# Quantising the weight a stage earlier, and rounding to eight bits in three passes

## The edit

The weight is loaded by ScalarE's queue at the end of the expert block and quantised there by VectorE, with one TensorE step between; the quantised weight is kept in the shared area through attention. In the eight-bit block the scales' chain is reordered and no longer handles the weight. A value v is rounded by adding and taking away a power-of-two-like lift: ScalarE makes |v| times a constant, and two VectorE passes do the rest. GpSimd has no work in that block, and VectorE scales and adds all five parts. The square root's table is called for before the last attention tile's result. Three buffers of v replace two.

```diff
@@ end of the expert block @@
+            act.dma_start(mem["weight8"].rearrange("p (k d) -> p k d", d=D),
+                          dram["L1_ffn_weight"].rearrange("(k p) d -> p k d", p=P)).then_inc(mem["weight8_in"], 16)
             act.wait_ge(S["u_summed"], 1)
...
             last.then_inc(S["u_summed"], 1)
+            pe.wait_ge(S["w8_most_ready"], 1)
+            nc.tensor.matmul(bank[1][:, 0:P], w8_most[:, 2:3].to_broadcast([P, P]), identity, start=True, stop=True
+                             ).then_inc(S["w8_wide"], 1)
...
             dve.wait_ge(S["z_added"], NT + 2)
+            weight8, w8 = mem["weight8"], mem["w8"]
+            dve.wait_ge(mem["weight8_in"], 16)
+            link(nc.vector.tensor_reduce(w8_most[:, 0:1], weight8, AX, ALU.max))
+            link(nc.vector.tensor_reduce(w8_most[:, 1:2], weight8, AX, ALU.min))
+            nc.vector.scalar_tensor_tensor(out=w8_most[:, 2:3], in0=w8_most[:, 1:2], scalar=-1.0, in1=w8_most[:, 0:1],
+                                           op0=ALU.mult, op1=ALU.max).then_inc(S["w8_most_ready"], 1)
+            dve.wait_ge(S["w8_wide"], 1)
+            link(nc.vector.tensor_reduce(w8_scale[:, 0:1], bank[1][:, 0:P], AX, ALU.max))
+            link(nc.vector.tensor_scalar(mem["w_unscale"][:, 0:1], w8_scale[:, 0:1], 1e-12, 1.0 / FP8_MAX, ALU.max, ALU.mult))
+            link(nc.vector.reciprocal(w8_scale[:, 1:2], mem["w_unscale"][:, 0:1]))
+            link(nc.vector.tensor_scalar(w8_v, weight8, w8_scale[:, 1:2], None, ALU.mult))
+            link(nc.vector.tensor_scalar(w8_lift.bitcast(I32), w8_v.bitcast(I32), 0x7FFFFFFF, None, ALU.bitwise_and))
+            link(nc.vector.tensor_scalar(w8_lift, w8_lift, ROUND_UP, ROUND_LEAST, ALU.mult, ALU.max))
+            link(nc.vector.tensor_tensor(w8_sum, w8_lift, w8_v, ALU.subtract))
+            nc.vector.tensor_tensor(w8, w8_lift, w8_sum, ALU.subtract).then_inc(S["w8_ready"], 1)
+            dve.wait_ge(S["w8_ready"], 1)
@@ attention block @@
-            sp.dma_start(mem["weight8"] ..., dram["L1_ffn_weight"] ...).then_inc(mem["weight8_in"], 16)
...
+            nc.scalar.activation(waited[:, 3:4], mem["ones"][:, 0:1], ACT.Sqrt)
             weighted(NT - 1, 1)
...
-            dve.wait_ge(mem["weight8_in"], 16)
-            link(nc.vector.tensor_reduce(mem["w_extremes"][:, 0:1], mem["weight8"], AX, ALU.max))
-            link(nc.vector.tensor_reduce(mem["w_extremes"][:, 1:2], mem["weight8"], AX, ALU.min))
@@ eight-bit block, ScalarE @@
-            nc.scalar.activation(var, var, ACT.Sqrt).then_inc(S["sd_ready"], 1)
+            nc.scalar.activation(var, var, ACT.Sqrt, bias=eps[:, 0:1], scale=1.0 / D).then_inc(S["sd_ready"], 1)
...
+                act.wait_ge(S["v_ready"], parts[h][-1] + 1)
+                nc.scalar.activation(lift[:, h % SLOTS, width], v[:, h % SLOTS, width], ACT.Abs, scale=ROUND_UP
+                                     ).then_inc(S["lift_ready"], 1)
...
-            scaled(0)
-            scaled(1)
+            for h in range(SLOTS):
+                scaled(h)
             for h in range(LAST + 1):
                 qT_out(h)
-                if h + 2 <= LAST:
-                    scaled(h + 2)
-                if 1 <= h <= HELPED:
-                    scale_result(h - 1)
+                if h + SLOTS <= LAST:
+                    scaled(h + SLOTS)
@@ eight-bit block, TensorE @@
-            for c in range(2):
-                last = nc.tensor.transpose(ps_rows[:, c, :], largest[:, c:c + 1], identity)
-            last.then_inc(S["extremes_out"], 1)
-            pe.wait_ge(S["row_ready"], 1)
-            nc.tensor.matmul(ps_wide, ones[0:1, :], largest_row[0:1], start=True, stop=True).then_inc(S["extremes_out"], 1)
+            nc.tensor.matmul(ps_wide, largest[:, 0:1].to_broadcast([P, P]), identity, start=True, stop=True
+                             ).then_inc(S["largest_wide"], 1)
@@ eight-bit block, VectorE: waits only where a value is needed, mean and extremes during the square root @@
+            apart = done(nc.vector.tensor_tensor(tmp, me, mo, ALU.subtract))
+            twice = done(nc.vector.tensor_tensor(mean, me, mo, ALU.add))
+            inside = done(nc.vector.tensor_tensor(var, se, so, ALU.add))
...
+            inverse = done(nc.vector.reciprocal(rstd, var))
+            need(farthest)
+            need(inverse)
+            far = done(nc.vector.tensor_tensor(below, above, rstd, ALU.mult))
+            need(far)
+            nc.vector.tensor_reduce(largest[:, 0:1], below, AX, ALU.max).then_inc(S["largest_ready"], 1)
...
+            dve.wait_ge(S["largest_wide"], 1)
+            widest = done(nc.vector.tensor_reduce(amax[:, 0:1], ps_wide, AX, ALU.max))
...
+            nc.vector.tensor_scalar(slopes.rearrange("p c t -> p (c t)"), spread.rearrange("p c t -> p (c t)"), scale8[:, 0:1],
+                                    None, ALU.mult).then_inc(S["scales_ready"], 1)
...
-                (five passes: clip, exponent, lift from the exponent, add, subtract)
+                nc.vector.scalar_tensor_tensor(out=lifted[:, s, width], in0=lift[:, r, width], scalar=ROUND_LEAST,
+                                               in1=v[:, r, width], op0=ALU.max, op1=ALU.subtract).then_inc(S["lifted_ready"], 1)
...
+                nc.vector.scalar_tensor_tensor(out=q8[:, s, width], in0=lift[:, r, width], scalar=ROUND_LEAST,
+                                               in1=lifted[:, s, width], op0=ALU.max, op1=ALU.subtract).then_inc(S["q_ready"], 1)
...
+            round_part(0)
+            for h in range(1, LAST + 1):
                 round_part(h)
-            for h in range(HELPED, LAST + 1):
-                finish(h)
+                if h >= 2:
+                    finish(h - 2)
+            finish(LAST - 1)
+            finish(LAST)
```

More of the change, by code:

```diff
@@ L123, in _build @@
     mem["weight8"] = mem["ARENA"][:, ARENA_WORDS - KD * D:]
+    W8_WORDS = KD * D // 2
+    mem["w8"] = mem["ARENA"][:, ARENA_WORDS - KD * D - W8_WORDS:ARENA_WORDS - KD * D].bitcast(BF16)
+    mem["free_words"] = ARENA_WORDS - KD * D - W8_WORDS
     mem["CONST"] = sb("CONST", CONST_WORDS)
@@ L139, in _build @@
     mem["gate_in"], mem["weight8_in"] = sem("gate_in"), sem("weight8_in")
-    mem["w_extremes"] = const.take(F32, 2)
+    mem["w_unscale"] = const.take(F32, 2)
     mean_aggregate(nc, dram, mem, sem)
@@ L145, in _build, with __init__, done, need @@
     fp8_product(nc, mem, sem)
+ROUND_UP = float(2 ** 20 - 2 ** 10)
+ROUND_LEAST = 1.5 * 2.0 ** 14
+class Steps:
+    def __init__(self, engine, semaphore):
+        self.engine, self.semaphore, self.count = engine, semaphore, 0
+    def done(self, instruction):
+        self.count += 1
+        instruction.then_inc(self.semaphore, 1)
+        return self.count
+    def need(self, count):
+        self.engine.wait_ge(self.semaphore, count)
 def layernorm_spread(nc, chain, stats, mean, var, tmp):
@@ L559, in mixture @@
     att_w1, att_w23 = after.take(F32, D), after.take(F32, 2)
+    w8_v, w8_lift, w8_sum = (after.take(F32, KD * D) for _ in range(3))
+    w8_most, w8_scale = after.take(F32, 4), after.take(F32, 4)
     u_wide = after.take(F32, 2, D)
@@ L593, in mixture @@
              "bias_left", "bias_picked", "att_w_in", "u_summed",
-             "u_ready", "product_ready", "product2_ready", "f_raw_ready")
+             "u_ready", "product_ready", "product2_ready", "f_raw_ready", "w8_most_ready", "w8_wide", "w8_ready")
     S = {name: sem("b_" + name) for name in names}
@@ L1179, in attention @@
     ln16 = mem["XLN"][:, NTP * D:NT * D].bitcast(FP16).rearrange("p (t d) -> p t d", d=2 * D)
-    arena = Region(mem["ARENA"], mem["ARENA"].shape[1] - KD * D)
+    arena = Region(mem["ARENA"], mem["free_words"])
     edge_in = arena.take(BF16, 2, N)
@@ L1212, in _ @@
                 sp.dma_start(edge_in[:, i], edges[:, i]).then_inc(edge_landed[i], 16)
-            sp.dma_start(mem["weight8"].rearrange("p (k d) -> p k d", d=D),
-                         dram["L1_ffn_weight"].rearrange("(k p) d -> p k d", p=P)).then_inc(mem["weight8_in"], 16)
             with sp.Fori(1, NT // 2) as g:
@@ L1483, in fp8_product @@
     x = mem["x"]
-    identity, identity16, ones = mem["identity"], mem["identity16"], mem["ones"]
-    mean, rstd = mem["mean"], mem["rstd"]
+    identity, identity16 = mem["identity"], mem["identity16"]
     psum = mem["PSUM"]
-    arena = Region(mem["ARENA"], mem["ARENA"].shape[1] - KD * D)
+    arena = Region(mem["ARENA"], mem["free_words"])
     PART = 4
@@ L1492, in fp8_product @@
     LAST = len(parts) - 1
[L1493 to L1497, removed]
+    w8 = mem["w8"].rearrange("p (k d) -> p k d", d=D)
+    SLOTS = 3
+    v, lift = (arena.take(F32, SLOTS, PART * D) for _ in range(2))
+    lifted = arena.take(F32, 2, PART * D)
     q8 = arena.take(BF16, 2, PART * D)
@@ L1499, in fp8_product @@
     qT = arena.take(BF16, 2, PART * KD, P)
-    result = arena.take(F32, 2, PART * D)
     small = Region(mem["SMALL"], SMALL_WORDS)
```

(136 more changed lines are left out.)

## The computation

```python
# x: 2048 x 256 float32, after the first three layers
def _L1_ffn_ref(x, weight):                      # x is the layer-normalised x, weight 256 x 256
    x_amax = jnp.max(jnp.abs(x2d))
    x_scale = FP8_MAX / jnp.maximum(x_amax, 1e-12)          # FP8_MAX = 448
    x_fp8 = jnp.clip(x2d * x_scale, -FP8_MAX, FP8_MAX).astype(jnp.float8_e4m3fn)
    w_amax = jnp.max(jnp.abs(weight))
    w_scale = FP8_MAX / jnp.maximum(w_amax, 1e-12)
    w_fp8 = jnp.clip(weight.T * w_scale, -FP8_MAX, FP8_MAX).astype(jnp.float8_e4m3fn)
    res = jnp.matmul(x_fp8.astype(jnp.float32), w_fp8.astype(jnp.float32).T)
    return res * (1.0 / x_scale * (1.0 / w_scale))
x = x + _L1_ffn_ref(_layernorm(x), L1_ffn_weight)
```

## Where the time went without the edit

| | before |
|---|---|
| times of the three runs | 623.81, 623.5, 621.16 us |
| span of the profiled execution | 620.1 us |
| TensorE busy | 490.9 us (79%) |
| VectorE busy | 441.6 us (71%) |
| ScalarE busy | 303.4 us (49%) |
| GpSimd busy | 140.5 us (23%) |
| expert results read back from | 391.70 us |
| attention block, first instruction | 428.24 us |
| eight-bit block, first instruction | 580.06 us |

### Its profile

The page is one execution under the profiler, slowest core; times in us unless marked ns, Lnnn a source line. Parts: engine busy times, 40 slices in busy tenths (PEclk is TensorE's granted clock), DMA queues, the critical chain, the costliest instruction groups (busy, mean ns, idle before and its releaser), DMA issues. The chain is left out here.

```text
span 620.1 us, 10341 instructions
## 1 busy us (share of the span) xinstructions
PE 490.9 (79%) x2713; PEld 355.9 (57%) x2714; DVE 441.6 (71%) x940; ACT 303.4 (49%) x587; POOL 140.5 (23%) x240
## 2 busy tenths in 40 slices
PE   2699999979367999999999998101299999999333
PEld 2456667658343666666666665001288888888222
DVE  4988888743554667566666664296788999995797
ACT  2833343417612333444444443055788888886352
POOL 1300000002327550444444444491000000000021
PEclk9899999995557999999999999555689999999756
DMA  8745449208329630222223221712011111100004
GB/s 290 321 136 178 161 144 382 86 2 247 102 63 346 212 119 26 77 85 86 87 85 92 85 85 60 250 38 85 34 69 69 68 68 68 68 34 0 0 0 135
DMA packets 37109, 70.40 MB, mean 114 GB/s; under 512 B 4347, under 2 KB 29698, under 8 KB 34274
## 3 DMA queue, kind: packets, MB, share of 16 engines
q1 hardware_dynamic: 31226, 58.59, 28.1%
q0 software_dynamic: 3792, 10.39, 4.7%
q10 hardware_dynamic: 2072, 1.20, 0.6%
HBM read 40.86 MB, written 18.83 MB: 96 GB/s over the span
## 5 line engine op out<-in xcount | busy, mean ns | idle before, releaser
L917 PE MATMUL PSUM<-ARENA,SMALL 128*128 (+1 forms) x252 | 95.0, 501 | 0.0
L821 ACT ACTIVATE SMALL<-SMALL 128x192 f32<-128x192 f32 x63 | 28.7, 456 | 106.1 <-DVE SMALL L1086 106.1
L1086 DVE TENSOR_SCALAR SMALL<-PSUM,SMALL 128x192 f32<-128x192 f32 x63 | 30.1, 477 | 66.3 <-PE PSUM L918 66.3
L939 PE MATMUL PSUM<-ARENA,SMALL 97*128 (+1 forms) x252 | 72.4, 410 | 1.4 <-ACT SMALL L804 1.4
L744 POOL DMA_INDIRECT token_y<-SMALL x47 | 46.2, 982 | 97.7 <-ACT SMALL L811 97.7
L348 PE MATMUL PSUM<-ARENA 128*128 128x512 f16 x256 | 59.9, 388 | 6.1 <-DVE ARENA L468 6.1
L1324 PE MATMUL PSUM<-XLN,ARENA 128*128 128x256 f32 x256 | 61.1, 382 | 0.0
L917 PEld LDWEIGHTS PSUM<-ARENA,SMALL 128*128 128x128 f32 x252 | 44.3, 196 | 17.8 <-issue 1.5
L939 PEld LDWEIGHTS PSUM<-ARENA,SMALL 97*128 97x128 f32 x252 | 43.4, 192 | 16.1 <-issue 12.6
L1324 PEld LDWEIGHTS PSUM<-XLN,ARENA 128*128 128x128 f32 x256 | 46.5, 192 | 5.3 <-issue 0.2
L1311 PE MATMUL PSUM<-CONST,ARENA 128*128 128x128 f32 x256 | 36.9, 280 | 12.4 <-ACT ARENA L1245 12.4
(11 more groups left out here) (259 smaller groups left out, 1094.2 us busy)
## 6 DMA issues: line engine op xcount, KB each, us to landing
ARENA<-adj SPq DMA_DIRECT2D x16, 1024.0 KB, 4.8
ARENA<-EDGES SPq DMA_DIRECT2D x16, 512.0 KB, 2.9
slot_x<-ARENA SPq DMA_DIRECT2D x6, 1032.0 KB, 13.1
ARENA<-L_ffn_expert_w SPq DMA_DIRECT2D x4, 1536.0 KB, 12.6
SMALL<-slot_x SPq DMA_DIRECT2D x47, 129.0 KB, 2.1
ARENA<-token_y SPq DMA_DIRECT2D x8, 512.0 KB, 6.8
ARENA<-L_ffn_expert_w SPq DMA_DIRECT2D x4, 768.0 KB, 14.9
X<-x SPq DMA_DIRECT2D x4, 512.0 KB, 7.6
```

The costliest lines, as they stand in the source:

```text
L917: nc.tensor.matmul(ps_h[s], xT[:, s, k, :], of_expert(w1, e, k), start=(k == 0), stop=False)
L939: last = nc.tensor.matmul(ps_y[s], tT[0:rows_, s, k, :], of_expert(w2, e, k, rows_), start=(k == 0), stop=(k == KI - 1))
L1086: nc.vector.tensor_scalar(gate[:, s], h[:, :, 0], c(3), c(5), ALU.min, ALU.max).then_inc(S["swi"], 1)
```

## Measured

New time over old: 0.983, so faster.

The changed kernel takes 612.0 us (median of 4 runs, 610.86 to 613.68) against 623.03 us for the kernel before (4 runs): a ratio of 0.983, 95% interval 0.9809 to 0.9851. The profiled execution took 610.86 us and has a span of 609.1 us.

What follows compares the result with a forecast made beforehand. The last stage was taken as bound by VectorE's nearly gapless chain before and by ScalarE after; 623.5 - 11 + 0.5 gave about 613 us. Predicted 613.0 us, 609.8 to 616.2 in 8 of 10 cases.

Steps and rivals of the forecast that it cites:

- the forecast 11: Last stage: the last pass ends near 605.5 instead of 616.6 us, 11 us saved.
- the forecast 0.5: Expert stage's end: the loss entered in the sum for the weight's work there, given as 0 to 1 us.
- The scales come 2.9 us earlier: Last stage's start: twelve fewer dependent steps, one a TensorE crossing of 0.6 us; scales at about 583.7 us.
- The first quantised part 6.2 us earlier: Last stage behind the scales: tiles, one lift and two VectorE passes; part ready at 586.8 instead of 593.0 us.
- four stretched passes: Last stage before the change: four rounding passes stretched beside GpSimd, the last starting at 592.30 us.
- ScalarE becomes the limit: Last stage's steady state: tiles, five lifts and five evictions take ScalarE 16.9 us, against some 15.5 us on VectorE.
- VectorE takes over every finish: Last stage: VectorE keeps two passes of 1.22 us per 1024 columns and adds every finish at about 1.28 us.
- 0 to 1 us lost at the expert stage's end: Ten VectorE weight operations, about 5 us, enter 16.33 us of idle time, ending about 398 beside GpSimd's first addition.
- The strongest opposing case: Expert stage: weight lands with the last expert results, combining starts some 12 us late, about 624 us; chance 0.02 slower, 0.05 within 0.5%.

## Afterwards

### Why the prediction was right

The forecast was 613.0 us, and 612.0 us was measured. The main cause is the shorter rounding on VectorE: with five passes put back, and everything else of the change kept, the kernel took 617.3 us and its last stage 6.4 us longer, about half of the 12.4 us that the last stage gained. The mechanism was right; that the number came so close is in part luck, since the last stage gained 1.4 us more than the forecast 11 and the expert stage lost 1.6 us more than the forecast 0.5. Point by point:

- **The scales come 2.9 us earlier, because the chain drops from 25 dependent steps to about 13.** Right: 2.7 us by the two traces. The chain from the stage's first step to the scales fell from 6.5 to 3.8 us. The count was too simple: the new chain of waits still lists 18 pieces of work, but eight of them take 0.13 us of it or less, because a step now waits only for what it needs, where nearly every VectorE step before took about 0.21; the one crossing through TensorE took 0.8 us, not 0.6. No run undid this part alone; the number is read from the chains of waits.
- **The first quantised part 6.2 us earlier (2.9 by the scales, 3.3 behind them).** Right: 3.1 us behind the scales, where VectorE no longer works on the weight first (1.8 us before) and GpSimd no longer stretches the passes. The prediction speaks of four stretched passes; the part has five, and two of them were stretched, to 1.38 us from the 0.44 us that they take where GpSimd rests, as the chain of the kernel before shows:

```profile
588.77 1.38 DVE ARENA L1664
...
590.17 1.38 DVE ARENA L1667
```

- **ScalarE becomes the limit, with 16.9 us of work, and the stage's last pass ends 11 us earlier.** Right: ScalarE's work measured 17.0 us, and the chain of waits runs on ScalarE from 585.34 to 597.66 with gaps of 0.02 us. Counted from each stage's start, the last result comes 12.4 us earlier (36.5 to 24.1 us). The forecast left 4.9 us from the scales to the last result beside ScalarE's work, for waits and the tail; it was 3.3 us. The last pass ended where the forecast had it (605.6 for 605.5) only because the stage also began 1.4 us later.
- **VectorE takes over every finish.** The text ahead of the prediction says that ScalarE and GpSimd finished the first three parts in the kernel before; it was the first two (2 and 4 tiles). The sum did not hang on it, since all five finishes were counted for the new kernel.
- **0 to 1 us lost at the expert stage's end.** This term was mis-sized: 2.1 us were lost. The prediction had the weight's work end at about 398 us and any stretching fall on GpSimd. The weight landed earlier than forecast (391.4 us instead of 392.5), but its operations, eleven and not ten, took 8.2 us with the wait for TensorE, not 5, and ended at 399.6 us; 2.2 us of that is one stretched pass. It was VectorE that was held up: a pass of 512 columns that takes 0.69 us alone took 2.87 us, because it began 0.02 us behind GpSimd's addition, and VectorE's first addition of results took 3.24 instead of 1.23 us beside GpSimd's second. With those passes moved out of the way and the weight still loaded and scaled there, 1.8 us came back.

Two VectorE passes with both inputs in SBUF waited out GpSimd's instruction and then ran at a little under their usual length: the weight's ended 0.55 us behind GpSimd's first addition (398.34 + 0.55 = 398.89; alone it takes 0.69 us), the addition of results 1.07 us behind GpSimd's second (401.81 + 1.07 = 402.88; alone 1.23 us). The Trainium skill, page "SBUF — State Buffer", section "SBUF: two separate sides", says that VectorE with two SBUF inputs and a GpSimd operation that reads SBUF lock each other out for a whole instruction. The trace agrees with it in these two passes, and also where GpSimd was given two of the final additions back: VectorE's additions from PSUM, the first beside GpSimd's, took 3.26 us for all three, which is no more than their usual 1.28, 1.28 and 0.74 us.

The strongest opposing case, the weight landing behind 4 MB of expert results, did not happen: VectorE had it 0.9 us after the first of those transfers was issued; its own was issued 2.1 us ahead of them.

What the parts of the change were worth in the last stage, to the end of the span, taken one after the other:

| step | last stage, us | gain, us | from |
|---|---|---|---|
| kernel before | 40.0 | | |
| GpSimd's weight passes and additions, and ScalarE's scaling, given to VectorE | 38.6 | 1.4 | with that alone changed: 620.65 us for 622.15 us |
| scales' chain | | 2.7 | chains of waits of both kernels |
| weight no longer in the stage, five passes still in place | 34.0 | 1.9 | scales to the first quantised part: 5.95 us with the weight's work, 4.03 us without |
| two VectorE passes and a lift on ScalarE instead of five passes | 27.6 | 6.4 | five passes put back alone: 617.3 us |

These are all of the 12.4 us. The earlier call for the square root's table belongs to the scales' step and was not tested alone. Nor were the third buffer of v and the other order on TensorE, but as long as there are five passes they show no gain: from the first quantised part to the last result it takes 22.65 us without them and 22.71 us with them. The order of the steps matters. In the changed kernel, giving two final additions back to GpSimd costs 2.3 us (614.0 us), and putting the weight's five passes back into the last stage costs nothing there and gives 1.8 us back in the expert stage (610.4 us). So the move of the weight gained nothing once the passes had changed: VectorE's waits for ScalarE's first lifts (1.83 and 1.57 us) hold the weight's five passes. Its extremes, taken out of the attention stage, gained nothing either: VectorE's 1.37 us there turned into a longer wait for ScalarE (1.62 instead of 0.38 us).

### What to carry to other kernels

When one engine's chain is nearly without gaps, count passes per tile on that engine and move one to the engine that idles; check that the new limit (here ScalarE, 17.0 us against VectorE's 15.6) still lies well below the old one (24.4 us of VectorE work behind the scales with five passes). Look at what runs beside a gap before filling it: work placed in VectorE's gap of 16 us cost 2 us because its last 3.6 us met GpSimd. Look also at when the first store can leave: where the first left 4.8 us later into the stage, the transfers added 1.9 us to the end.

### What the runs showed of the hardware

TensorE's granted clock stayed at its lower level (0.50 of full speed, 1.2 GHz) through most of the last stage. At the end it rose towards the upper level (2.4 GHz) in the changed kernel (0.91) and in the kernel before (0.78), and stayed at 0.50 with five passes. The rows by stretch (stretch, length, busy of PE, PEld, DVE, ACT, POOL, granted clock, DMA share, GB/s) of the last two stretches, first the kernel after, then the kernel before, then the one with five passes:

```profile
597.00:601.50 4.50, 3.80 (x22) 2.70 (x23) 4.09 (x4) 4.18 (x6) 0.00 (x0) 0.50 0.17 58
601.50:605.60 4.10, 2.48 (x20) 1.40 (x17) 3.86 (x5) 0.60 (x2) 0.00 (x0) 0.91 0.67 227
```

```profile
604.00:612.50 8.50, 3.61 (x21) 2.23 (x19) 8.25 (x9) 3.30 (x5) 2.34 (x1) 0.50 0.28 93
612.50:616.60 4.10, 2.58 (x17) 1.84 (x16) 3.20 (x3) 0.60 (x1) 0.00 (x0) 0.78 0.38 128
```

```profile
600.00:607.00 7.00, 3.37 (x20) 2.05 (x17) 6.79 (x10) 1.03 (x2) 0.00 (x0) 0.50 0.24 82
607.00:611.30 4.30, 3.14 (x16) 2.03 (x16) 3.02 (x3) 0.60 (x1) 0.00 (x0) 0.50 0.36 122
```

Ahead of the rise TensorE was busy 3.80 of 4.50 us in the changed kernel, where parts follow each other closely, and 3.61 of 8.50 us in the kernel before; with five passes it was busy 3.37 of 7.00 us and the clock did not rise. From the last quantised part to the start of the last additions it took 1.4 us (602.24 to 603.68) in the changed kernel, 2.2 us before and 2.5 us with five passes. The same eight matmuls on the chain of waits, in the changed kernel and with five passes:

```profile
602.77 0.89 PE PSUM L1625 x8
```

```profile
607.66 1.72 PE PSUM L1623 x8
```

So, by an estimate from these rows, about 1 us of the 6.4 us that the five passes cost came by way of TensorE's clock, and not of VectorE's work; no run tested the clock by itself.
